# Up sums accumulated in PSUM, down pieces between the products, h rounded on VectorE

## The diff under test

The products of a half slot come in another order and most are accumulated in PSUM: bank pa takes P1 and later A12*B21; ScalarE copies P1 from pa to pb, where S2*T2, S1*T1 and S4*B22 are added one after the other, and ScalarE copies the two states between (q and v) to SBUF. VectorE forms only the two sums with the bank p7, of which there are two, one for g and one for u. The down matmuls of a slot are cut into pieces of three, which stand between the up products. VectorE rounds h in place of ScalarE. GpSimd makes the rests of h and the weight additions. The extra tile for odd squares goes. At the opening the rounding of x and the first half slot are reordered, and one matmul on the identity opens pb. The diff shows the new lines; the lines that they replace are the functions above.

```diff
     def product(ps, left, right, p, m, gu, begin):
...
+        for k, (w, a) in enumerate(((uw_hi, xb_lo), (uw_hi, xb_hi), (uw_lo, xb_hi))):
             last = pe.matmul(ps[:, :], w[p][:, left, gu, :], a[m][:, right, :],
                              start=(begin and k == 0), stop=(k == 2), skip_group_check=True)
         return last
...
+    def down_part(e, i, tile, part, at):
         t = quad(e, i)
...
+        p, first, closes = i % FP, at in (0, 2), i % FP == FP - 1
+        f, n = ((0, 0), (1, 1), (0, 1), (1, 0))[tile]
+        if part == 0:
+            if i % FP == 0 and first:
                 if isinstance(t, int) and t == 0:
                     pe.wait_ge(x1_ready, B)
                 else:
...
+                    pe.wait_ge(down_taken, e * PAIRS * 2 + i // FP * 2 - 1 + n)
+            pe.wait_ge(hi_done, t * 4 + tile + 1)
+        else:
+            pe.wait_ge(lo_done, t * 4 + tile + 1)
+        for k, (w, a, d) in enumerate(((dw_hi, h_hi, 0), (dw_lo, h_hi, 0), (dw_hi, h_hi, 1),
+                                       (dw_lo, h_hi, 1), (dw_hi, h_lo, 0), (dw_hi, h_lo, 1))):
+            if k // 3 == part:
+                last = pe.matmul(down_ps[n][d][:, :], w[:, p, f, d * P:(d + 1) * P], a[tile][:, :],
+                                 start=(i % FP == 0 and first and k in (0, 2)),
+                                 stop=(closes and not first and k >= 4), skip_group_check=True)
+        if closes and not first and part == 1:
+            last.then_inc(down_done, 1)
+    def half(e, i, gu, between):
+        t = quad(e, i)
+        p, m = i % FP, i // FP % PAIRS
+        later = not (isinstance(t, int) and t == 0)
+        opens_pair = isinstance(e, int) and e == 0 and p == 0 and gu == 0 and i < QUADS
+        if gu == 0 and m == 0:
+            pe.wait_ge(w_ready, e * FP + i // QUADS * FP + p + 1)
+        if opens_pair:
+            pe.wait_ge(xblk_ready, 2 * m + 1)
+        if gu:
+            pe.wait_ge(silu_done, t * 4 + 1)
+        elif later:
+            pe.wait_ge(h_done, t * 4 - 3)
+        product(pa, A11, B11, p, m, gu, True).then_inc(p1_done, 1)
+        if later:
+            pe.wait_ge(c21_done, t * 2 - 1 + gu)
+        between(0)
+        product(p7[gu], S3, T3, p, m, gu, True)
+        between(1)
+        pe.wait_ge(p1_copied, t * 2 + gu + 1)
+        product(pb, S2, T2, p, m, gu, False).then_inc(p6_done, 1)
+        product(pa, A12, B21, p, m, gu, False).then_inc(p2_done, 1)
+        between(2)
+        if opens_pair:
+            pe.wait_ge(xblk_ready, 2 * m + 2)
+        pe.wait_ge(q_copied, t * 2 + gu + 1)
+        product(pb, S1, T1, p, m, gu, False).then_inc(p5_done, 1)
+        between(3)
+        pe.wait_ge(v_copied, t * 2 + gu + 1)
+        product(pb, S4, B22, p, m, gu, False).then_inc(p3_done, 1)
+        pe.wait_ge(c22_done, t * 2 + gu + 1)
+        product(p7[gu], A22, T4, p, m, gu, False).then_inc(p4_done, 1)
...
     def slot(e, i, last):
...
+        def beside_g(k):
+            if k == 1:
+                down_part(e, i, 0, 0, 0)
+            if k == 2:
+                down_part(e, i, 0, 1, 0)
+            if k == 3:
+                if last and i >= FP:
+                    pe.wait_ge(c21_done, 2 * quad(e, i) + 2)
+                    transpose_out(i - FP, p7[1])
+                down_part(e, i, 3, 0, 1)
+                down_part(e, i, 3, 1, 1)
+        def beside_u(k):
+            if k == 0 and last and i >= FP:
+                pe.wait_ge(y_ready, i - FP + 1)
+            if k == 1:
+                down_part(e, i, 1, 0, 2)
+            if k == 2:
+                down_part(e, i, 1, 1, 2)
+            if k == 3:
+                down_part(e, i, 2, 0, 3)
+                down_part(e, i, 2, 1, 3)
+        half(e, i + 1, 0, beside_g)
+        half(e, i + 1, 1, beside_u)
+    def last_slot(e, i):
+        for at, tile in enumerate((0, 1, 2, 3)):
+            for part in range(2):
+                down_part(e, i, tile, part, (0, 2, 3, 1)[at])
...
+    def copy_p1(t, gu):
+        act.wait_ge(p1_done, t * 2 + gu + 1)
+        if gu:
+            act.wait_ge(silu_done, t * 4 + 3)
+        elif not (isinstance(t, int) and t == 0):
+            act.wait_ge(h_done, t * 4 - 1)
+        act.copy(pb[:, :], pa[:, :]).then_inc(p1_copied, 1)
+    def copy_q(t, gu):
+        act.wait_ge(p6_done, t * 2 + gu + 1)
+        if gu or not (isinstance(t, int) and t == 0):
             act.wait_ge(c21_done, t * 2 + gu)
...
+        act.copy(q_sum, pb[:, :]).then_inc(q_copied, 1)
+    def copy_v(t, gu):
+        act.wait_ge(p5_done, t * 2 + gu + 1)
+        if gu or not (isinstance(t, int) and t == 0):
+            act.wait_ge(c22_done, t * 2 + gu)
+        act.copy(v_sum, pb[:, :]).then_inc(v_copied, 1)
+    def silu(tile, t, src, count, value):
         act.wait_ge(count, value)
...
+        if src is not None and not (isinstance(t, int) and t == 0):
+            act.wait_ge(lo_done, t * 4 - 3 + tile)
+        act.activation(g_tile(tile), g_tile(tile) if src is None else src[:, :], ACT.Silu).then_inc(silu_done, 1)
...
     def slot(e, i, last):
...
+        t = quad(e, i) + 1
+        c, p = prep_of(e, i, last)
+        first = isinstance(e, int) and e == 0
+        copy_p1(t, 0)
+        copy_q(t, 0)
+        silu(0, t, pa, p2_done, t * 2 + 1)
+        if p is not None:
+            w_high(c, p, 0)
+        copy_v(t, 0)
+        if last and i >= FP:
+            copy_out(i - FP, i - FP, p7[1])
+        if p is not None:
+            w_high(c, p, 1)
+        silu(1, t, None, c22_done, t * 2 + 1)
+        silu(2, t, pb, p3_done, t * 2 + 1)
+        copy_p1(t, 1)
+        silu(3, t, None, c21_done, t * 2 + 1)
+        if p is not None:
+            w_sums_high(c, p)
+        if first and i == 2:
             x_high(1, (B11, B21, B22))
...
+        copy_q(t, 1)
+        if first and i == 2:
+            x_sums_high(1, 0)
+        copy_v(t, 1)
+        if first and i == 2:
+            x_sums_high(1, 1)
...
+    def x_sums_low(m, part):
+        dve.wait_ge(xhi_done, 5 * m + 4 + part)
+        to = slice(T2, T3 + 1) if part == 0 else slice(T4, T1 + 1)
+        dve.tensor_tensor(xb_lo[m][:, to, :], x_parts[m][:, 2 - 2 * part:4 - 2 * part, :],
+                          xb_hi[m][:, to, :].bitcast(F32), ALU.subtract).then_inc(xblk_ready, 1)
     def sum_22(t, gu, dst):
...
+        dve.wait_ge(v_copied, t * 2 + gu + 1)
+        if not (isinstance(t, int) and t == 0):
+            if gu:
+                dve.wait_ge(h_done, t * 4 - 2)
+            else:
+                dve.wait_ge(lo_done, t * 4 - 2)
+        dve.tensor_tensor(dst, v_sum, p7[gu][:, :], ALU.add).then_inc(c22_done, 1)
     def sum_21(t, gu, dst):
...
+        dve.wait_ge(p4_done, t * 2 + gu + 1)
+        if not (isinstance(t, int) and t == 0):
+            if gu:
+                dve.wait_ge(h_done, t * 4)
+            else:
+                dve.wait_ge(lo_done, t * 4)
+        dve.tensor_tensor(dst, q_sum, p7[gu][:, :], ALU.add).then_inc(c21_done, 1)
+    def hidden(tile, t, u, count, value):
+        dve.wait_ge(count, value)
+        dve.wait_ge(silu_done, t * 4 + tile + 1)
+        dve.tensor_tensor(g_tile(tile), u, g_tile(tile), ALU.mult).then_inc(h_done, 1)
+    def high(tile, t):
+        dve.wait_ge(h_done, t * 4 + tile + 1)
+        dve.tensor_copy(h_hi[tile][:, :], g_tile(tile)).then_inc(hi_done, 1)
+    def last_hidden(t):
+        sum_21(t, 1, u_sum[1])
+        high(2, t)
+        hidden(3, t, u_sum[1], c21_done, t * 2 + 2)
+        high(3, t)
+    def take(at, n, e):
+        dve.wait_ge(down_done, at)
+        for j in range(BPB):
+            b = BPB * n + j
+            for d in range(DT):
+                last = dve.scalar_tensor_tensor(acc[:, d, cols(b)], down_ps[n % 2][d][:, j * S:(j + 1) * S],
+                                                coef[:, bass.ds(e * B + b, 1)], acc[:, d, cols(b)],
+                                                ALU.mult, ALU.add)
+        last.then_inc(down_taken, 1)
+    def slot(e, i, last):
+        t = quad(e, i) + 1
+        c, p = prep_of(e, i, last)
+        first = isinstance(e, int) and e == 0
+        last_hidden(t - 1)
+        if i == FP:
+            take(e * PAIRS * 2 + 2, 1, e)
+        if i == 0 and not first:
+            take(e * PAIRS * 2, 3, e - 1)
+        sum_22(t, 0, g_tile(1))
+        sum_21(t, 0, g_tile(3))
+        if i % FP == FP - 1:
+            take(e * PAIRS * 2 + i // FP * 2 + 1, i // FP * 2, e)
+        if p is not None:
+            w_low(dve, c, p)
+        hidden(0, t, pa[:, :], p2_done, t * 2 + 2)
+        high(0, t)
+        if p is not None:
+            w_sums_low(dve, c, p)
+        if first and i == 2:
+            x_low(1)
+            x_sums_low(1, 0)
         sum_22(t, 1, u_sum[0])
...
+        hidden(1, t, u_sum[0], c22_done, t * 2 + 2)
+        if first and i == 2:
+            x_sums_low(1, 1)
+        high(1, t)
+        hidden(2, t, pb[:, :], p3_done, t * 2 + 2)
...
+    def low(tile, t):
+        pool.wait_ge(hi_done, t * 4 + tile + 1)
```

(179 more changed lines are left out.)

132 lines of the change are left out of this document (10 added, 122 removed).

## The computation

```python
# x: (8, 256, 256); key: (8, 256, 256); 8 experts, D = 256, F = 1024, all float32
q = x + braak_embed[stages][..., None]
x = x + softmax(q @ key^T) @ key
h = x
g = einsum('bsd,edf->ebsf', h, Wg)
u = einsum('bsd,edf->ebsf', h, Wu)
experts = einsum('ebsf,efd->ebsd', silu(g) * u, Wd)
expert_output = einsum('be,ebsd->bsd', gating, experts)
shared = (silu(h @ Sg) * (h @ Su)) @ Sd
x = x + (1 - sg) * expert_output + sg * shared
```

## Baseline

| what | value |
|---|---|
| median of three runs | 1225.27 us (1224.95 to 1230.35) |
| the profiled execution, its own time | 1225.7 us |
| its span | 1224.0 us |
| TensorE matmul busy | 1183.7 us, 97% |
| VectorE busy | 931.0 us, 76% |
| ScalarE busy | 547.1 us, 45% |
| GpSimd busy | 440.8 us, 36% |
| chain that ended last | PE 71%, DVE 17%, issue 7% |

### Profiler output for the unedited kernel

How to read it: one execution, slowest core, us unless ns; L and a number is a source line. 1 busy time by engine, 2 the same in 40 slices (tenths; PEclk the granted TensorE clock), 3 DMA queues, 4 the chain that set the end, 5 groups by cost and what they waited for, 6 DMA issues and landing times.

```text
span 1224.0 us, 16385 instructions
## 1 busy us (share of the span) xinstructions
PE 1183.7 (97%) x5026; PEld 919.1 (75%) x5026; DVE 931.0 (76%) x1454; ACT 547.1 (45%) x903; POOL 440.8 (36%) x327
## 2 busy tenths in 40 slices
PE   9699999999999999999999999999999999999997
PEld 8577777777777777777777777777777777777776
DVE  4788688768877878678867887687768887788655
ACT  4554354435443435344534444354435453445333
POOL 3734333333333333333333333332333333333323
PEclk9899999999999999999999999999999999999999
DMA  7110010001010001000100100010001010000001
GB/s 199 46 33 27 1 53 26 27 1 46 8 52 0 26 27 52 0 26 26 39 13 0 51 27 26 0 51 27 26 0 40 13 52 0 26 26 26 1 18 52
DMA packets 56189, 36.31 MB, mean 30 GB/s; under 512 B 3442, under 2 KB 55922, under 8 KB 56130
## 3 DMA queue, kind: packets, MB, share of 16 engines
q1 hardware_dynamic: 55776, 34.88, 9.7%
q0 software_dynamic: 352, 0.82, 0.4%
q10 hardware_dynamic: 2, 0.00, 0.0%
HBM read 33.59 MB, written 2.10 MB: 29 GB/s over the span
## 4 chain that ended last, share of the span: by engine, by line
PE 71%; DVE 17%; issue 7%; ACT 2%; POOL 1%; DMA 1%; DVEq 1%; SPq 0%; ACTq 0%
PE bank L336 40%; PE bank L387 19%; PE bank L391 10%; DVE gate L681 4%; DVE sums L671 3%; DVE g_odd L681 2%; DVE sums L660 1%; DVE sums L654 1%; PE bank L328 1%; DVE w_raw L221 1%; DMA kn<-in_fside_BxSxS 1%; DVE uw_lo L229 1%; ACT sums L510 1%; DVE xb_lo L647 0%; DVE acc L711 0%
## 5 line engine op out<-in xcount | busy, mean ns | idle before, releaser
L799 POOL TENSOR_TENSOR h_lo<-gate,h_hi 128x512 fp32r<-128x512 f32 x252 | 343.8, 1376 | 746.0 <-ACT h_hi L527 746.0
L336 PE MATMUL bank<-xb_lo,uw_hi 128*128 128x512 f32 x1008 | 417.1, 414 | 29.5 <-DVE xb_lo L647 8.4
L336 PE MATMUL bank<-xb_hi,uw_hi 128*128 128x512 f32 x1008 | 394.9, 392 | 0.0
L336 PE MATMUL bank<-xb_hi,uw_lo 128*128 128x512 f32 x1008 | 394.6, 391 | 0.0
L336 PEld LDWEIGHTS bank<-xb_lo,uw_hi 128*128 128x128 f32 x1008 | 189.3, 188 | 144.1 <-DVE sums L671 38.7
L527 ACT CAST h_hi<-gate 128x512 fp32r<-128x512 f32 x252 | 155.9, 622 | 235.7 <-DVE gate L681 227.4
L387 PE MATMUL bank<-h_hi,dw_hi 128*128 128x512 f32 x576 | 225.0, 391 | 0.2 <-ACT h_hi L527 0.2
L387 PE MATMUL bank<-h_hi,dw_lo 128*128 128x512 f32 x576 | 224.7, 390 | 0.0
L336 PEld LDWEIGHTS bank<-xb_hi,uw_lo 128*128 128x128 f32 x1008 | 189.7, 188 | 41.8
L336 PEld LDWEIGHTS bank<-xb_hi,uw_hi 128*128 128x128 f32 x1008 | 190.1, 189 | 30.4
L654 DVE TENSOR_TENSOR sums<-sums,bank 128x512 f32<-128x512 f32 x144 | 98.7, 686 | 147.9 <-PE bank L336 102.0
(11 more groups left out here) (83 smaller groups left out, 922.9 us busy)
## 6 DMA issues: line engine op xcount, KB each, us to landing
w_raw<-in_L_cond_Wg SPq DMA_DIRECT2D x64, 128.0 KB, 2.2
w_raw<-in_L_cond_Wu SPq DMA_DIRECT2D x64, 128.0 KB, 2.4
d_raw<-in_L_cond_Wd SPq DMA_DIRECT2D x32, 256.0 KB, 3.0
xn<-in_x SPq DMA_DIRECT2D x8, 256.0 KB, 8.4
kn<-in_fside_BxSxS SPq DMA_DIRECT2D x8, 256.0 KB, 8.7
w_raw<-in_L_cond_Sg SPq DMA_DIRECT2D x8, 128.0 KB, 2.3
w_raw<-in_L_cond_Su SPq DMA_DIRECT2D x8, 128.0 KB, 2.5
d_raw<-in_L_cond_Sd SPq DMA_DIRECT2D x4, 256.0 KB, 3.2
```

Source lines behind the costliest of these rows:

```text
L336: last = pe.matmul(ps[:, :], w[p][:, left, gu, :], a[m][:, right, :], start=(begin and k == 0), stop=(k == 2), skip_group_check=True)
L799: pool.tensor_tensor(h_lo[tile][:, :], g_tile(tile, i), h_hi[tile][:, :].bitcast(F32), ALU.subtract).then_inc(lo_done, 1)
```

## A guess before measuring

TensorE was taken to bound the expert part, at 15.0 us a slot. From 1225 us, minus 74 us of lost waits, plus 11 us of remaining wait, came 1162 us, range 1151 to 1188.

## Timing with the edit

New time over old: 0.950, so faster.

The kernel after takes 1165.39 us (median of 4 runs, 1164.20 to 1166.63), the kernel before beside it 1226.57 us. The ratio is 0.950, with a 95% interval of 0.947 to 0.9525: 61 us less. The profiled execution took 1166.47 us, its span is 1164.8 us.

A forecast was written before the change was run, and what follows sets the result against it.

The forecast's parts named there:

- The room: Expert part: a slot took 16.04 us against TensorE's floor of 15.0 us; 74 us in 72 slots lost to waits.
- The stop of 1.33 us between two starts: TensorE starts 713.25 and 714.58 us, before the change: example of lost time, VectorE's sum held TensorE, 0.94 us shown idle.
- That cover is enough: Up products: six matmuls, 1.36 us, before each dependent step; ScalarE's 0.584 us copy fits, with some 0.6 us left.
- the shorter list of VectorE: VectorE loses three of five sums per half slot and the weight additions, but gains rounding four tiles of h a slot.
- 11 us of wait: VectorE's product sum before the last up product: 0.3 us of wait remains in each of 36 weight slots.
- GpSimd's work, under 10 us in a slot of 15: GpSimd, per slot: four rests, 5.5 us, plus four additions in half the slots, under 4 us; it fits in 15.
- The weight additions: The additions that prepare weights leave VectorE; on GpSimd, four in half of the slots, estimated at under 4 us.
- The slower end: Late ScalarE copies, 0.6 us in 144 halves, and 0.6 us more where rounding delays h: 1323 us; slower, chance 0.05.
- The opening and the tail: Parts of the kernel expected to hardly move; no term in the sum.

## Looking back

### Why the prediction was right in the sum, and where it missed

**The main cause.** (A slot is the work on one square of hidden tiles, 42 up and 24 down matmuls; there are 72. A weight slot is one of the four in eight that also prepare weights. The rest of an operand is what its rounding leaves over.) The kernel became 61 us faster because the down matmuls now stand between the up products and cover the waits between them, while no long weight work stands in VectorE's list ahead of a sum that TensorE needs. Both halves are needed. The kernel after with its 24 down matmuls back in one block took 1440.8 us instead of 1165.4 us. The kernel before with the down matmuls in pieces (and half of the taking of their results moved) took 1295.5 us, since a g sum stood behind 5 us of weight work and its cover was gone; about 31 of the 68 us that this cost, by an estimate, are matmuls at half clock behind stops of over 2 us. With the weight work also lightened and moved it took 1183.6 us, 47 us less than the kernel before beside it, with all its VectorE sums; with the lightened work and no pieces 1249.9 us, 19 us more. So some three quarters of the gain need neither the accumulation in PSUM (where TensorE adds the products up, with ScalarE's copies between, instead of VectorE) nor the rounding on VectorE. That the weight work must not stand ahead of a sum was tested on the kernel before alone; in the kernel after the one test put weight additions where there was room.

**The room.** The prediction took 66 matmuls of 0.2275 us as the floor of a slot, 15.0 us, and 16.04 us as its length, so 74 us to win. That was right: with h rounded on ScalarE the new kernel runs at 15.02 us a slot and 1150.7 us in all. The stop of 1.33 us between two starts that it gave as its example is a rare one, though: six times in the kernel before, after the down results were taken. The usual slot lost its 0.9 us in three small stops and their restarts.

**That cover is enough.** The prediction said that each dependent step has six matmuls, 1.36 us, in front of it, and that a copy of 0.584 us fits. Right: of the stops at up products only single ones in the first 121 us are left, the longest with 2.3 us of idle time, and copies took 0.57 to 0.59 us. It put the gain down to this and to the shorter list of VectorE without parting them; the runs part them as above.

**What remains.** It expected 11 us of wait, 0.3 us in each of 36 weight slots, at VectorE's sum ahead of the last up product, because two roundings and rests of weights come between. (VectorE prepares weights in 34 slots; for two the work is done in the opening.) The size was near: 15.25 instead of 15.02 us a slot, and 14.7 us less with the rounding elsewhere. The place was wrong, so that the size came near is luck. That sum is not what TensorE stopped for in slot after slot: one wait of 2.3 us is all that it caused. TensorE stopped one slot later, ahead of the second piece of down matmuls of tile 3, which needs GpSimd's rest of that tile: 0.31 us and 0.10 us of restart. The rest came late since VectorE's rounding of that tile took 1.41 us beside GpSimd's rest of tile 2, and that rest took 1.68 us where the median is 1.30 us. The prediction had summed GpSimd's work, under 10 us in a slot of 15, and concluded that it fits. The sum was right and did not answer the question: one rest was late though GpSimd idled 4.2 us later in the same slot. It also gave the rounding on VectorE no duration; it took 202.7 us of VectorE's busy time, and with it back on ScalarE the kernel is 14.7 us faster. Whether the collision with GpSimd or the time of the roundings in VectorE's list weighs more, no run separates.

**The weight additions.** The prediction named them among what is taken from VectorE. Put back into a free place there, they changed nothing: 1165.4 us again.

**The slower end.** It said that ScalarE's copies might come late in every half and give 1323 us. That did not come, but the same chain without pieces took 1440.8 us: the risk was real, and the place of the pieces decides it.

**The opening and the tail.** Expected hardly to move. Of the 59.2 us by which the span fell, 2.1 us were won before the second square and 3.4 us from the last square's first up matmul on, its own slot's part included. The prediction had no term for them.

### What to carry to other kernels

When the engine at the limit stops many times for small waits, measure one period of its work against the count of its instructions times their distance; busy shares and the idle column showed less than half of the loss here. In this kernel independent work was worth most in front of each dependent step, but before a block is cut up, look at what the block covered: the longest instructions in the lists of the other engines must move out from ahead of what is waited for. And that an engine's sum of work fits in the period does not say that each of its pieces is in time.

### What the runs showed of the hardware

- A cast of VectorE from SBUF to SBUF, 128x512 in float32, took from 0.42 to 1.41 us (median 0.526, mean 0.704 us). The long ones stood beside a GpSimd instruction: all 73 of over 1.3 us overlapped one, and of the 143 under 0.45 us a single one did. One started at 698.46 us and ended at 699.87 us, GpSimd's ended at 699.58 us. The Trainium skill, page "SBUF — State Buffer", section "Who interferes with whom", says that copies and casts of VectorE in a mode with two ports and GpSimd share a port pair that one of them holds for a whole instruction; these numbers agree with it. GpSimd was slowed too: the rest that started at 692.95 us took 2.21 us, against a median of 1.30 us, while VectorE worked out the rests of the weight sums from 692.79 to 694.01 us. With the rounding on ScalarE GpSimd's mean rest fell from 1.50 to 1.33 us.
- Each stop of TensorE costs its wait and about 0.11 us more: the matmul after it is followed at 0.33 us instead of 0.227 us. Before, 207 such restarts added up to 22.6 us that no idle column shows.
- After a long stop TensorE can fall to half its clock for a while. In the kernel before with pieces it stood still for 2.4 us ahead of 645.49 us; the windows around that stop (window, its us, busy us and instructions of PE, PEld, DVE, ACT and POOL, granted clock, DMA share, GB/s) read

```profile
640.00:645.40 5.40, 3.22 (x15) 2.33 (x13) 5.37 (x9) 2.75 (x4) 1.44 (x1) 1.00 0.00 0
...
646.80:650.20 3.40, 3.40 (x10) 2.63 (x9) 2.06 (x3) 0.37 (x1) 0.00 (x0) 0.52 0.63 192
650.20:655.00 4.80, 4.80 (x23) 3.96 (x22) 2.65 (x5) 1.22 (x2) 1.97 (x2) 1.00 0.01 2
```

  The granted clock of 0.52 is nearly all at 1.2 GHz, and the starts stood 0.43 us apart instead of 0.227 us; at 650.2 us it was back at 2.4 GHz. That kernel had 35 stops of over 2 us, and the clock fell 20 times, each time during one of them or within 1.5 us behind it. Its mean granted clock was 0.964. Not every such stop did it: the single one of the kernel after (2.33 us of idle time ahead of 116.87 us) left the granted clock at 1.00. And many short stops did not do it: the kernel after with its down matmuls in one block, 213 us slower than the kernel before, with all but three of its stops from 60 us on under 1 us, was granted 0.998. So a long stop can cost more than its length.
